# One more superblock looked up by sorting, fewer gathered, and look-ups as wide as each rank needs

## The diff under test

19 superblocks are sorted and looked up, 6 are gathered; the loop has 18 iterations instead of 17, with 8 gathered groups in each instead of 10, and the first phase takes 6 instead of 5. The buffers of gathered groups go from 5 to 4. A look-up of a rank reads `WIDTHS[j]` blocks, its own number, where all eight ranks of a step read the same number; the copies on VectorE keep one width a step, the widest of its ranks. Columns of `found` that a narrow rank doesn't write are zeroed once at the start.

```diff
-GATHERED = 7
-SORTED = 18
+GATHERED = 6
+SORTED = 19
-WIDTH = (4, 6, 7, 7, 7, 8, 8, 8, 8, 8, 8, 8, 7, 7, 6, 5)
-BACK = (12.0, 10.0, 12.0, 13.0, 12.0, 14.5, 15.0, 15.5, 16.25, 17.5, 17.0, 16.5, 15.0, 16.0, 14.0, 13.0)
+WIDTHS = (
+    2, 2, 3, 3, 3, 4, 4, 4, 5, 5, 5, 5, 5, 5, 5, 6, 6, 6, 6, 6, 6, 6, 6, 6, 6, 6, 6, 6, 6, 6, 6, 6,
+    7, 7, 7, 7, 7, 7, 7, 7, 7, 7, 7, 7, 7, 7, 7, 8, 8, 8, 8, 8, 8, 8, 8, 8, 8, 8, 8, 8, 8, 8, 8, 8,
+    8, 8, 8, 8, 8, 8, 8, 8, 8, 8, 8, 8, 8, 8, 8, 8, 8, 8, 8, 8, 8, 8, 8, 8, 8, 8, 8, 8, 7, 8, 7, 7,
+    7, 7, 7, 7, 7, 7, 6, 6, 7, 7, 6, 6, 6, 6, 6, 6, 5, 5, 6, 5, 5, 5, 4, 4, 5, 4, 4, 4, 4, 3, 3, 2,
+)
+WIDTH = [max(WIDTHS[x * RANKS:(x + 1) * RANKS]) for x in range(STEPS)]
+BACK = (4.0, 7.0, 9.0, 11.0, 11.25, 12.75, 14.0, 14.5, 16.0, 17.0, 17.0, 15.75, 14.0, 14.25, 10.25, 3.0)
...
-RP = 5
+RP = 4
-P_STEPS = [2, 4, 5, 7, 8, 10, 11, 13, 14, 15]
-FIRST_STEPS = [11, 12, 13, 14, 15]
+P_STEPS = [2, 4, 6, 7, 9, 11, 13, 15]
+FIRST_STEPS = [10, 11, 12, 13, 14, 15]
...
+            for i in range(2):
+                nc.vector.memset(found[i][:], 0.0).then_inc(found_zero, 1)
...
-                        n = WIDTH[x] * H
+                        blocks = WIDTHS[x * RANKS + r]
+                        n = blocks * H
                         for a in range(NA):
                             for part in range(2):
-                                rows = table[:, part, first + a:first + a + NA * (WIDTH[x] - 1) + 1:NA, :]
+                                rows = table[:, part, first + a:first + a + NA * (blocks - 1) + 1:NA, :]
```

More of the change, by code:

```diff
@@ L1 @@
+import itertools
 from contextlib import ExitStack
@@ L51, in start_of @@
     x = j // RANKS
-    return int(min(max((49 * (2 * j + 1)) / 128 - BACK[x], 0) // 1, CHUNKS - NA * WIDTH[x]))
+    return int(min(max((49 * (2 * j + 1)) / 128 - BACK[x], 0) // 1, CHUNKS - NA * WIDTHS[j]))
 START = [start_of(j) for j in range(P)]
@@ L279, in bass_gnn_preln @@
         chain = sem("chain")
+        found_zero = sem("found_zero")
         var_done = sem("var_done")
@@ L521, in _ @@
             for x in range(STEPS):
-                nc.gpsimd.memset(width_row[:, x * RANKS:(x + 1) * RANKS], float(WIDTH[x]))
+                for w, same in itertools.groupby(range(x * RANKS, (x + 1) * RANKS), lambda j: WIDTHS[j]):
+                    same = list(same)
+                    nc.gpsimd.memset(width_row[:, same[0]:same[-1] + 1], float(w))
                 nc.gpsimd.memset(back_row[:, x * RANKS:(x + 1) * RANKS], float(BACK[x]))
@@ L1082, in _ @@
             pe.wait_ge(ident_done, 1)
+            pe.wait_ge(found_zero, 2)
             turns = [0]
```

## The computation

```python
h = jnp.maximum(_layernorm(x, axis=-1), 0.0)          # (12500, 16)
rf = edge_attr_64 @ W_review.T                         # (400000, 16)
m = ((h @ W_node.T)[src] + rf) * edge_weight1           # one message for an edge
return x + jax.ops.segment_sum(m, dst, num_segments=12500)
```

## Baseline

| | |
|---|---|
| median of three runs | 1784.96 us |
| the profiled execution, its span | 1797.96 us, 1796.2 us |
| TensorE matmul busy | 1456.4 us (81%) |
| VectorE busy | 1407.6 us (78%) |
| ScalarE, GpSimd busy | 926.3 us (52%), 913.1 us (51%) |
| mean granted TensorE clock | 0.928 |
| chain that ended last | PE 65%, DVE 16%, issue 13%; PE `found` L1133 alone 46% |
| from 846.5 to 931.0 us | PE 75.0, DVE 66.4, ACT 47.3, POOL 50.9 us busy of 84.5; clock 0.98 |
| from 990 to 1010 us, a phase's end | PE 15.0, DVE 11.5 us busy of 20; clock 0.83 |

### Profiler output for the unedited kernel

One profiled execution on the slowest core, in us unless ns is written; L12 is line 12 of the kernel. 1 busy time (PEld: TensorE's weight loads), 2 busy tenths in 40 slices (PEclk: granted clock), 3 DMA queues, 4 the chain that ended last, 5 costly groups with the idle time before them and its releaser, 6 DMA issues.

```text
span 1796.2 us, 105490 instructions
## 1 busy us (share of the span) xinstructions
PE 1456.4 (81%) x39872; PEld 1396.0 (78%) x39872; DVE 1407.6 (78%) x3301; ACT 926.3 (52%) x3944; POOL 913.1 (51%) x930
## 2 busy tenths in 40 slices
PE   0117998979897989798979798989798989797955
PEld 0117897979897979797979797988798988797953
DVE  7998887878787878786878687878687878686875
ACT  1111365556565556564656465556465656464653
POOL 2340565556564556564646455656465656464400
PEclk9658998999999999998999999999899999898976
DMA  3404354545454545454545454555455545454563
GB/s 114 84 10 98 95 127 111 123 113 131 113 131 110 124 118 126 112 131 106 133 106 142 99 130 110 129 120 121 98 142 119 128 114 125 103 131 97 142 102 53
DMA packets 507269, 203.08 MB, mean 113 GB/s; under 512 B 470271, under 2 KB 487396, under 8 KB 506460
## 3 DMA queue, kind: packets, MB, share of 16 engines
q1 hardware_dynamic: 475845, 186.76, 41.2%
q0 software_dynamic: 28000, 7.22, 4.3%
q10 hardware_dynamic: 2865, 1.61, 0.5%
HBM read 192.50 MB, written 2.99 MB: 109 GB/s over the span
## 4 chain that ended last, share of the span: by engine, by line
PE 65%; DVE 16%; issue 13%; DVEq 4%; ACT 1%; DMA 1%; ACTq 0%; SPq 0%
PE found L1133 46%; PE seg L1171 11%; PE seg L1161 5%; DVE big L792 2%; PE edge_h L1147 2%; DVEq L902 2%; DVE perm L887 1%; DVE big L737 1%; DMA big<-in_src_dram 1%; DVE by_rank L736 1%; DVE big L736 1%; DVE by_rank L737 1%; DVE found L854 1%; DVE by_rank L914 1%; DVEq L894 1%
## 5 line engine op out<-in xcount | busy, mean ns | idle before, releaser
L553 POOL DMA_INDIRECT vals_p<-h_ext,idx_t x875 | 893.5, 1021 | 719.4 <-PE seg L1161 485.1
L1133 PE MATMUL found<-table,big 128*128 128x128 f16 (+4 forms) x18432 | 1013.2, 218 | 138.3 <-issue 63.5
L1133 PEld LDWEIGHTS found<-table,big 128*128 128x128 f16 x18432 | 960.8, 102 | 167.7 <-issue 77.5
L615 ACT ACTIVATE mid<-mid,wgt_t 128x48 f32<-128x48 f16 x2250 | 534.4, 320 | 195.6 <-DVE mid L867 194.4
L792 DVE TENSOR_SCALAR big<-low_all,own 128x2004 f16<-128x2004 f16 x580 | 410.0, 748 | 4.0 <-DMA low_all<-low_dram 3.7
L615 ACT ACTIVATE sel_p<-hit_p,wgt_t 128x48 f32<-128x48 f16 x875 | 216.9, 322 | 311.4 <-DVE hit_p L867 272.9
L1171 PE MATMUL seg<-mid 128*32 128x48 f32 x13500 | 269.8, 211 | 46.4 <-issue 23.4
L1171 PEld LDWEIGHTS seg<-mid 128*32 128x32 f32 x13500 | 233.7, 113 | 58.0 <-issue 41.7
L906 DVE SCALAR_TENSOR_TENSOR acc<-seg,count_s,acc 96x48 f32 x450 | 118.9, 264 | 201.7 <-issue 95.2
L887 DVE TENSOR_TENSOR perm<-edge_no,pos_t 128x1280 f16<-128x1280 f16 (+1 forms) x270 | 190.5, 706 | 0.0
L848 DVE COPY_PREDICATED found<-bits,found 125x512 f32<-125x512 uint8 (+1 forms) x270 | 156.9, 581 | 34.5 <-PE found L1133 34.4
(11 more groups left out here) (133 smaller groups left out, 529.5 us busy)
## 6 DMA issues: line engine op xcount, KB each, us to landing
low_all<-low_dram SPq DMA_DIRECT2D x144, 501.0 KB
mid<-in_edge_attr_dram SPq DMA_DIRECT2D x450, 160.0 KB
vals_p<-in_edge_attr_dram SPq DMA_DIRECT2D x180, 160.0 KB
vals_p<-h_ext,idx_t POOLq DMA_INDIRECT x875
big<-in_dst_dram SPq DMA_DIRECT2D x1, 1562.5 KB
big<-in_edge_weight_dram SPq DMA_DIRECT2D x1, 1562.5 KB
h_ext<-mid SPq DMA_DIRECT2D x2, 781.2 KB
big<-in_src_dram SPq DMA_DIRECT2D x1, 1125.0 KB
```

The costliest lines, as they stand in the source:

```text
L553: pool.indirect_dma_start(vals_p[:, slot_of(q), j, R:F], None, h_ext, bass.IndirectOffsetOnAxis(ap=idx_t[:, q * J + j:q * J + j + 1], axis=0),
L615: last = nc.scalar.activation(sel[:, j, :], hit[:, j, :], ACT.Copy, scale=wgt_t[:, bass.ds(tile + j, 1)])
L1133: last = nc.tensor.matmul(found[x % 2][:, r * P:r * P + n], hot[:, x // 2 % 2, a, col:col + P], rows, start=(a == 0 and part == 0), stop=( ...
```

## Forecast, written ahead of the run

TensorE was taken to set the pace inside a phase. The loop's +6.5 us, the sort's 4.6 and some 1 us, less about 3 in the first phase, made +9 us, 1794; expected 1793 us, 8 in 10 between 1770 and 1816.

## Measured

Slower: a run takes 3.6% more time than it did.

The changed kernel takes 1852.9 us, the median of ten runs (1850.04 to 1860.42), against 1790.85 us for the kernel before in the same comparison (1779.3 to 1811.3): a ratio of 1.036, 95% interval 1.032 to 1.040. It is 62 us slower; the prediction was 1793 us, 1770 to 1816.

The account below looks back on a forecast made before the run.

Parts of the forecast that it names:

- The price of a phase, 89.3 us: Loop: one phase lasts 1428.4 / 16 = 89.3 us in the trace, the price of the nineteenth superblock.
- the sort, about 5.6 us: Before the loop, on VectorE: one superblock in 18 more adds 4.6 us, and some 1 us for the other passes.
- 3 were expected: First look-up phase, before the loop: it becomes about 3 us shorter.
- The work that the change removes: TensorE in each phase: narrower look-ups and two gathered groups fewer save 4.3 us, 4.6 with less VectorE work.
- A block less: TensorE's look-ups: one block less for one rank is worth 0.82 / 16 = 0.051 us.
- two gathered groups: TensorE's sums in a phase: two gathered groups fewer save 2 x 0.55 us.
- Inside a phase TensorE sets the pace: Loop phases: look-ups and sums form the chain, VectorE releases it only at the start; each phase shortens by 4.6 us.
- the 55 us that its blocks were priced at: Look-ups in all phases: the widths by rank alone are worth 3.2 us a phase, 55 us in all.
- The strongest way to slower: Narrow steps: VectorE almost fills them, only 3 us a phase return: +37 us, 1822 us; over 1% slower had 0.26.

## Afterwards

### Why the prediction was wrong

The main cause: the nineteenth superblock costs a whole phase more, 86.9 us, and 7 us before the loop. To pay for that, each of the eighteen phases had to be some 5 us shorter than 89.3. TensorE's work in a phase did fall by 4.3 us, but the phase by only 2.3, because TensorE's work alone was not what limited it. Delivery of TensorE's instructions and VectorE's work for a step limit it together, and the change relieves neither. With both lifted at once (the loop 128 instructions further on, VectorE's one-hot columns made for half their width) a phase took 81.8 us and the kernel 1759.5 us instead of 1852.9; each alone gave 1833.0 and 1825.2.

- **The price of a phase, 89.3 us, and of the sort, about 5.6 us, were nearly right.** A phase of the kernel before does last 89.3 us in its trace; what lies before the loop came out 7.0 us longer, and the first phase 2.1 us shorter where 3 were expected. The sort's two directions had been taken as about equal, 42.1 us each; the other takes 38.0.
- **The work that the change removes was right.** A block less was priced at 0.051 us, two gathered groups at 1.1 us, 4.3 us of TensorE's work a phase. Over the loop iterations TensorE's busy time went from 1264.9 / 16 = 79.05 us a phase to 1270.6 / 17 = 74.74: 4.3 us less. Over the whole run it is 1455.8 us after 1456.4, with one superblock more. That it agrees to a tenth is in part luck: the granted clock stood at the lower level, half the upper, for 9.4 us a phase instead of 6.8, so that at an equal clock its work would have fallen by up to 1.3 us more, by an estimate from these two times.
- **The step that failed: "Inside a phase TensorE sets the pace", and so what it saves is returned, 4.6 us a phase.** 2.3 us were returned. Its reason was a wait for VectorE's choices of only 16.1 us in ten phases; the same view has 27.3 us more for VectorE's last copy of a phase (`by_rank`) and 37.3 us without a releaser. That TensorE's other idle time would stay as it was had no reason given, and it grew from 10.2 to 12.2 us a phase. Eighteen times the missing 2.3 us are 41 us of the miss of 60. Of the rest, 13 us are the base: the traced run of the kernel before took 1797.96 us, and what was worked out from it was added to a median of 1784.96.
- **Where the savings went, first half: instructions.** The trace has idle time inside look-ups, at places where no semaphore is waited for, 3.5 us a phase before and 7.2 after; with the sums, where it shrank, all idle time without a releaser is 5.6 us a phase before and 7.6 after, the whole growth of TensorE's idle time. Each gap ends 1.2 to 1.7 us after a packet of 16,384 bytes of the instruction queue lands, and neighbouring places lie 256 and 255 instructions apart. When the same loop was moved by 64 instructions (matmuls of the first look-up issued again ahead of it), four of the gaps moved by 64 instructions. A narrow look-up issues as many instructions as a wide one and uses them up sooner. With the ranks widened again to their step's width, 52 blocks more a superblock, TensorE worked 37.5 us more and the kernel took 1850.3 us, no longer than 1852.9: what narrowing saves at the new split is spent in standing still.
- **Where they went, second half: VectorE.** When the same loop was moved by 128 instructions, the gaps inside look-ups fell from 130 to 16 us, all idle time without a releaser from 129 to 42, and the time by only 20. Three waits of TensorE, for VectorE's choices and ScalarE's copies, grew from 26 to 105 us in their place. That VectorE took much of it is shown by the run that lightened it as well: 93 us together, where the two alone make 48. A third of what both gain in a phase, 1.8 of 5.1 us, is TensorE's busy time, which fell while the granted clock stood at its lower level for 4.2 us a phase instead of 9.4 (8.8 and 8.9 with one limit lifted); the other 3.3 are idle time.
- **The two parts of the change.** The narrowing alone, with 18 sorted and 7 gathered superblocks, took 1759.9 us beside 1786.3 (ratio 0.993, 0.985 to 1.001): 13 to 26 of the 55 us that its blocks were priced at, and not clear of noise. The split alone, without the narrowing, took 1850.3 beside 1793.2 (1.035, 1.024 to 1.046). The split is what made the kernel slower, and in it the narrowing is worth nothing.
- **The strongest way to slower was named** as VectorE filling the narrow steps, 3 us a phase, 1822 us. Its direction and half of its mechanism held; 2.3 us came back. The instruction supply was not thought of, although the page before showed an instruction queue with 354 packets and its chain from 985 to 1115 us 3.60 us of "issue" in the middle of a look-up:

```profile
996.96 0.43 PE found L1133 x9
997.39 3.60 issue
1000.99 3.85 PE found L1133 x55
```

Where the loop happens to lie is worth some 20 us by itself. With the loop moved by 64 instructions the time fell by 17 us although TensorE idled 12.1 us a phase where it had idled 12.2, so not all of that is gaps, and what else it is stays open.

How much of the gaps comes from the gathered sums' new steps, and how much from the loop's new place alone, wasn't separated: with the narrowing alone the loop lay where it had lain, and its gaps were 2.6 us a phase, fewer than the 3.5 before. The kernel before with VectorE lightened or its loop moved was not run, so how the two limits share there is open. The runs with one matmul for a tile's sum were little help, since such a sum took 0.87 us a group instead of 0.49.

### What to carry to other kernels

Price a larger count of phases against what a phase really ends on: a busy share of 81% with no wait of TensorE inside the steps looks like a TensorE limit, but "issue" in the middle of a run of matmuls is a limit too, which cutting columns and not instructions does not relieve. Here it fed the gaps at the new split (100 to 130 us inside look-ups), though not at the old one (59 to 45). Where two engines are both within some per cent of the pace, the work taken off one comes back as its waiting; runs with each lightened, and with both, tell it. And a change that moves a long unrolled loop can shift the time by a per cent on its own, so a difference of that size needs a run with the same loop at another place.

### What the runs showed of the hardware

In the changed kernel the instruction queue brings 18.9 packets of 16,384 bytes in every phase of the loop, each about 1.0 us in transfer, in 99 of 100 cases at least 3.1 us apart. TensorE starts again 1.3 to 1.55 us after the landing (8 in 10 gaps), and a gap can last 3.6 us. Moving the loop by 64 instructions moved four of the gaps by 32 matmul pairs exactly; the kernel took 17 us less, with as much idle time. The granted clock stood at 1.2 GHz for 9.4 us a phase where TensorE idled 12.2 us in it, and for 4.2 where it idled 8.9, more than half of it at a phase's start, after the idle time there. Sums by three matmuls of 32 columns (the last gathered one of 16) for each of a group's five tiles took 0.49 us a group; by one matmul of 96 columns, 0.87 us.
